# A second engine for half of each round's count copy in a one-core graph network kernel

### Which function is being tuned?

```python
agg = jax.ops.segment_sum(x[src], dst, num_segments=x.shape[0])
h = agg + x
h = jax.nn.relu(h @ W1 + b1) @ W2 + b2      # then batch norm, residual
```

### What was edited?

In rounds 0 to 51 ScalarE copies only the first bank (400 columns), and VectorE copies the second into the same staging tile. VectorE does it in its own loop right behind the one-hots of the next round. The semaphore `selection_copied` then rises by two in each of these rounds, so every wait for it counts by `copies_until`. Rounds 52 to 151 keep the single copy on ScalarE.

```diff
--- before.py
+++ after.py
@@ -124,6 +124,7 @@
 BPAIRS = UNROLL // 2
 PICK = 2 * U - 1
 EDGE_BASE = ROUNDS
+EDGE_COPIED = ROUNDS + LEAD
 EDGE_SELECTED = EDGE_BASE + 1
 AFTER_PIECE = [2, 8, 14]
 AFTER_TABLES = 20
@@ -407,6 +408,10 @@
             c0 = product_bank(i)
             return qkv3[:, i % NW, c], ps[:, c0:c0 + c.stop - c.start]
 
+        def copies_until(r):
+
+            return r + min(r, LEAD)
+
         def w3(a):
             return a.rearrange("p (w f) -> p w f", f=D)
 
@@ -602,7 +607,7 @@
 
             sp.wait_ge(sem("sums_known"), 1)
             for r in range(ROUNDS):
-                sp.wait_ge(sem("selection_copied"), r + 1)
+                sp.wait_ge(sem("selection_copied"), copies_until(r + 1))
                 sp.dma_start(sums_rows[r * P:(r + 1) * P, :], stage_u16[r % STAGES_U]).then_inc(sem(f"sums_stored{r % STAGES_U}"), 16)
                 if r == AFTER_TABLES + 10:
                     sp.wait_ge(sem("params_ready"), 5)
@@ -1238,11 +1243,27 @@
                     if r == AFTER_SUM + 3 * p:
                         residual(p)
 
+            half_regs = [v.alloc_register(f"half{i}") for i in range(LOOK)]
+
+            def second_bank(r):
+
+                if r * PER % PS == 0:
+                    v.wait_ge(sem("pieces_ready"), r * PER // PS + 1)
+                if r % LOOK == 0:
+                    v.load(half_regs, fine_half[:, r:r + LOOK])
+                if r >= STAGES_U:
+                    v.wait_ge(sem(f"sums_stored{r % STAGES_U}"), r // STAGES_U * 16)
+                v.wait_ge(sem("selected"), r + 1)
+                at = v.snap(half_regs[r % LOOK], min_val=0, max_val=2 * BANK)
+                v.tensor_copy(stage_u16[r % STAGES_U][:, BANKW:UW], ps[:, bass.DynSlice(at + BANK, BANKW)]).then_inc(sem("selection_copied"), 1)
+
             for r in range(ROUNDS):
                 if r >= PAIRS:
                     v.wait_ge(sem("selected"), r + 1 - PAIRS)
                 onehots_of(lanes16[r % PAIRS], P, fine_src, r)
                 onehots_of(places16[r % PAIRS], GW, fine_idx, r).then_inc(sem("selectors_made"), 1)
+                if 1 <= r <= LEAD:
+                    second_bank(r - 1)
                 beside_round(r)
                 w, past = divmod(r - LEAD, WROUNDS)
                 if past == 0 and w > LAG:
@@ -1654,7 +1675,7 @@
                     v.wait_ge(sem("selected"), EDGE_SELECTED + pair_of(k, j) + 1)
                     select_rows(k + 1 + ahead // BPAIRS, ahead % BPAIRS)
                 if j % 2:
-                    v.wait_ge(sem("selection_copied"), EDGE_BASE + pair_of(k, j) + 1)
+                    v.wait_ge(sem("selection_copied"), EDGE_COPIED + pair_of(k, j) + 1)
                 v.wait_ge(sem(f"landed{j % RING}"), edges_gathered(k, j))
                 v.wait_ge(sem(f"ring_in{j % RING}"), ROWS_IN + slot_uses(k, j) * 16 * U)
                 v.tensor_tensor(ring[j % RING], ring[j % RING], gath_lo[j % RING], ALU.add).then_inc(sem("e_added"), 1)
@@ -1758,8 +1779,9 @@
                     a.wait_ge(sem(f"sums_stored{r % STAGES_U}"), r // STAGES_U * 16)
                 a.wait_ge(sem("selected"), r + 1)
                 at = a.snap(half_regs[r % LOOK], min_val=0, max_val=2 * BANK)
-                a.activation(stage_u16[r % STAGES_U].rearrange("p (k c) -> p k c", k=2),
-                             ps[:, bass.DynSlice(at, 2 * BANK)].rearrange("p (k c) -> p k c", k=2)[:, :, 0:BANKW],
+                banks = 1 if r < LEAD else 2
+                a.activation(stage_u16[r % STAGES_U].rearrange("p (k c) -> p k c", k=2)[:, 0:banks, :],
+                             ps[:, bass.DynSlice(at, 2 * BANK)].rearrange("p (k c) -> p k c", k=2)[:, 0:banks, 0:BANKW],
                              ACT.Copy).then_inc(sem("selection_copied"), 1)
                 beside_round(r)
                 w, past = divmod(r - LEAD, WROUNDS)
@@ -2072,7 +2094,7 @@
                     pe.load(column_regs, fine_columns[:, r * PER:(r + LOOK) * PER])
                 pe.wait_ge(sem("selectors_made"), r + 1)
                 if r:
-                    pe.wait_ge(sem("selection_copied"), r)
+                    pe.wait_ge(sem("selection_copied"), copies_until(r))
                 for u in range(PER):
                     at = pe.snap(column_regs[r % LOOK * PER + u], min_val=0, max_val=3 * BANK + 3 * GW)
                     i = pe.matmul(ps[:, bass.DynSlice(at, GW)], lanes16[r % PAIRS][:, u * P:(u + 1) * P], places16[r % PAIRS][:, u * GW:(u + 1) * GW],
@@ -2091,7 +2113,7 @@
             multiply_blocks(NW - 1, range(NW))
             turn_window(NW - 2)
             turn_window(NW - 1)
-            pe.wait_ge(sem("selection_copied"), ROUNDS)
+            pe.wait_ge(sem("selection_copied"), copies_until(ROUNDS))
             for b, (c0, n) in enumerate(BANKS):
                 pe.wait_ge(sem("gin_sum"), NW if b >= 5 else tiles_of(b)[-1] + 1)
                 pe.matmul(ps[:, c0:c0 + n], Wt[:, W_GIN1, :], bufA[:, c0:c0 + n], start=True, stop=True).then_inc(sem("gin_mm1"), 1)
@@ -2257,7 +2279,7 @@
             def pick(pair, home):
 
                 pe.wait_ge(sem("selectors_made"), EDGE_BASE + pair + 1)
-                pe.wait_ge(sem("selection_copied"), EDGE_BASE + pair)
+                pe.wait_ge(sem("selection_copied"), EDGE_COPIED + pair)
                 for b in range(NW):
                     i = pe.matmul(ps[:, B7:B7 + D], sel_home[home][:, b * P:(b + 1) * P], h[:, b, :], start=b == 0, stop=b == NW - 1)
                 i.then_inc(sem("selected"), 1)
```

### What does the profiler show before the change?

The page is one execution under the profiler, slowest core; times in us unless marked ns, Lnnn a source line. Parts: engine busy times, 40 slices in busy tenths (PEclk is TensorE's granted clock), DMA queues, the critical chain, the costliest instruction groups (busy, mean ns, idle before and its releaser), DMA issues.

```text
span 1970.7 us, 42340 instructions
## 1 busy us (share of the span) xinstructions
PE 1666.2 (85%) x12249; PEld 1519.8 (77%) x12250; DVE 1382.4 (70%) x3115; ACT 585.9 (30%) x1339; POOL 836.3 (42%) x888
## 2 busy tenths in 40 slices
PE   4565699998579999999999967599989888888886
PEld 2333488887579999989899854589978888888885
DVE  5757688885767767686768464877777677777774
ACT  1225333333324444353434216400011111111112
POOL 1000000000377777777777301000047777777772
PEclk9565599999759778697869568799989999999998
DMA  3112455552344444454444010034534444444442
GB/s 90 60 51 74 134 168 168 168 168 61 110 125 132 130 129 133 125 134 129 132 126 121 2 58 1 0 93 142 148 90 124 119 116 117 120 122 112 123 115 65
DMA packets 190839, 213.56 MB, mean 108 GB/s; under 512 B 34397, under 2 KB 169576, under 8 KB 190728
## 3 DMA queue, kind: packets, MB, share of 16 engines
q1 hardware_dynamic: 157288, 129.19, 22.3%
q0 software_dynamic: 33440, 82.96, 15.2%
HBM read 174.21 MB, written 37.81 MB: 108 GB/s over the span
## 4 chain that ended last, share of the span: by engine, by line
PE 54%; POOL 16%; DVE 12%; issue 11%; DMA 3%; ACT 2%; DVEq 0%; POOLq 0%; ACTq 0%; SPq 0%
POOL gath L754 13%; PE ps L2169 10%; PE ps L2078 7%; PE ps L2056 7%; PE ps L2133 6%; PE ps L2251 6%; PE ps L2173 4%; PE ps L2172 3%; DMA gath<-h_rows,idx_stage 2%; DVE onehot L1201 2%; POOL gath L739 2%; POOL scratch L739 1%; PE ps L2230 1%; DVE stat L846 1%; PE ps L2223 1%
## 5 line engine op out<-in xcount | busy, mean ns | idle before, releaser
L754 POOL DMA_INDIRECT gath<-h_rows,idx_stage x385 | 373.9, 971 | 341.3 <-DMA h_rows<-h 224.3
L739 POOL DMA_INDIRECT gath<-qv_rows,idx_stage x220 | 216.0, 982 | 448.8 <-DMA qv_rows<-qkv 381.0
L2262 PE MATMUL ps<-h,scratch 128*128 128x128 f32 x2750 | 321.0, 277 | 4.3 <-DVE scratch L1636 3.9
L2262 PEld LDWEIGHTS ps<-h,scratch 128*128 128x128 f32 x2750 | 316.1, 194 | 5.4 <-DVE scratch L1636 4.8
L1636 DVE TENSOR_TENSOR scratch<-score,ps 128x3200 f32<-128x3200 f32 x55 | 191.7, 3488 | 78.5 <-PE ps L2277 75.0
L739 POOL DMA_INDIRECT scratch<-qv_rows,idx_stage x220 | 211.1, 960 | 67.5 <-issue 60.6
L1761 ACT ACTIVATE qkv<-ps 128x800 uint16 x152 | 127.2, 837 | 262.5 <-PE ps L2078 262.5
L1858 ACT ACTIVATE gath<-gath 128x512 f32<-128x512 f32 x110 | 69.1, 630 | 395.9 <-DVE gath L1660 383.6
L2133 PE MATMUL ps<-qkv,hT 128*128 x880 | 161.7, 341 | 19.8 <-DVE hT L1342 19.2
L2277 PE MATMUL ps<-onehot,gath 128*128 128x128 f32 x880 | 123.2, 289 | 62.5 <-DVE onehot L868 42.8
L2078 PE MATMUL ps<-onehot 128*128 128x100 f16 x816 | 109.5, 237 | 64.1 <-DVE onehot L1201 37.8
(11 more groups left out here) (339 smaller groups left out, 2733.1 us busy)
## 6 DMA issues: line engine op xcount, KB each, us to landing
gath<-sums_rows SPq DMA_DIRECT2D x200, 200.0 KB, 2.9
sums_rows<-qkv SPq DMA_DIRECT2D x152, 200.0 KB, 1.9
gath<-in_edge_attr SPq DMA_DIRECT2D x440, 64.0 KB
score<-dst_rows SPq DMA_DIRECT2D x110, 128.0 KB
gath<-h_rows,idx_stage POOLq DMA_INDIRECT x385
gath<-qv_rows,idx_stage POOLq DMA_INDIRECT x220
scratch<-qv_rows,idx_stage POOLq DMA_INDIRECT x220
score<-edge_src SPq DMA_DIRECT2D x55, 64.0 KB, 3.0
```

The costliest lines, as they stand in the source:

```text
L739: pool.indirect_dma_start(of_group(j)[:, u, :], None, qv_rows[:, :], bass.IndirectOffsetOnAxis(ap=idx_stage[:, j // RING, i:i + 1], axis=0 ...
L754: pool.indirect_dma_start(gath[:, i, 0:width], None, table[:, :], bass.IndirectOffsetOnAxis(ap=idx_stage[:, j // RING, i:i + 1], axis=0)). ...
L2262: i = pe.matmul(ps[:, B7:B7 + D], sel_home[home][:, b * P:(b + 1) * P], h[:, b, :], start=b == 0, stop=b == NW - 1)
```

### How fast was the old version?

| what | value |
|---|---|
| median of 3 runs | 1983.25 us (1976.39 to 1988.98) |
| the profiled execution's own time, and its span | 1972.31 us, 1970.7 us |
| busy in the span: PE, DVE, ACT, POOL | 1666.2, 1382.4, 585.9, 836.3 us |
| 60 to 250 us (190 us): busy PE, DVE, ACT | 113.26, 125.64, 71.21 us |
| 250 to 300 us: busy PE, DVE, ACT | 49.73, 41.66, 17.58 us |
| granted clock 60 to 100, 100 to 150, 150 to 200, 250 to 300 us | 0.50, 0.60, 0.53, 1.00 |

### What did the forecast say?

In the first 52 rounds either ScalarE's copy or VectorE bounds: 5 to 6 us gained, 9 to 12 us lost, 3 to 7 us longer, taken as 7. Predicted 1990 us, between 1974 and 2006 us; within 1%: 0.82.

### Faster or slower?

Slower: a run takes 2.2% more time than it did.

The changed kernel takes 2027.7 us, the median of 4 runs (2017.08 to 2048.74), beside 1979.82 us (1972.01 to 1988.98). The ratio is 1.0222 with a 95% interval of 1.0151 to 1.0293, about 44 us more, where 7 us more were forecast. The ratio leaves out the run of 2048.74 us, which ran in a slower state, and as this is also the profiled execution (span 2047.1 us), its own stretches overstate the difference somewhat.

A forecast was written before the change was run, and what follows sets the result against it.

The forecast's parts named there:

- The rounds behind 52 and the other layers don't change: Count rounds after the first 52 and all other layers: claimed unchanged, adding nothing to the forecast time.
- A light round: First 52 rounds, those waiting on ScalarE's copy: each 0.29 us shorter, 5 to 6 us over 18 to 22 rounds.
- The other rounds: First 52 rounds, where VectorE is awaited: its 0.55 us copy adds 13 to 18 us, 9 to 12 us after waits.
- the discount: First 52 rounds: a third of the 13 to 18 us loss vanishes in VectorE's waits for TensorE and ScalarE.
- More on the upper side: First 52 rounds: VectorE can't make one-hots three rounds ahead, so of 3 to 7 us longer, 7 us is taken.
- The strongest way to the other side: First 52 rounds: VectorE's copies fall nearly all into gaps, most rounds await the copy; 15 us gained, 1968 us.

### Why was the prediction wrong?

The main cause of the slowdown is not in the count rounds. **The added VectorE instructions moved VectorE's attention loop to a place in its program where VectorE stands still for 3.65 to 4.23 us at each turn, with two packets of the instruction queue starting within each wait.** In the changed kernel VectorE waits 31.2 us in 8 waits of up to 4.2 us ahead of the first instruction of the body, where before there is none, and the instruction queue carries 35 packets between 650 and 1050 us where before it carried none. The change puts 179 instructions more on VectorE ahead of that loop, and the loop's body of 316 is the same. The kernel before with 51 empty VectorE instructions ahead of that loop (each only counts up a semaphore that nobody awaits), and not one other edit, took 2015.91 us, 1.0151 times the time before (1.0086 to 1.0215), about 30 us more. With 128 empty instructions it took 1982.13 us, 0.9985 times (0.9947 to 1.0023), no difference. The changed kernel with 77 empty instructions took 1993.27 us, 1.0047 times (1.0012 to 1.0082). In the profiled executions eight turns of the loop took 446 and 447 us in the two kernels with the waits, and 398 to 412 us in the four without (the kernel before, the one with 128 empty instructions, the changed one with 77, and one in which VectorE waits as in the change but doesn't copy).

So the 44 us part into about 9 us in the rounds and about 35 us in the attention loop: 1.0222 - 1.0047 = 0.0175 of 1985 us. With the intervals of the two ratios the 35 us are good to some 15 us either way; the 30 us that 51 empty instructions cost lie within that.

The wait comes at the turn of the loop, with fetches beside it, and comes and goes with the place of the loop: there with shifts of 51 and 179, not with 0, 128 and 256. So the two shifts that stall lie 128 apart, and so do the three that don't. That fits blocks of 128 instructions, the estimate from the packets' 8,192 bytes and the 125.6 records between two of them. That the packets at the turn carry the loop's first instructions is the author's reading: the trace shows when they start and how large they are, and not what they hold. How many blocks VectorE keeps at a time, and where the loop lies in them, no run here shows.

Point by point:

- *The rounds behind 52 and the other layers don't change, a term of nothing in the sum.* This is the step that failed. Rounds 52 to 151 did not change (round 52 came 9.3 us later, the last round 9.5 us later), but the attention loop, which is another layer's, took 446 us for eight turns in place of 408 us. The prediction took code that isn't edited for code that runs the same, and left out that the edit moves VectorE's attention loop in its program, here by 179 instructions.
- *A light round, in which TensorE waits only for the copy, becomes 0.29 us shorter, 5 to 6 us in all.* A little too much. By the starts of ScalarE's copies in the two traces, 21 rounds became shorter, by 4.5 us together, 0.21 us each. VectorE's copy took 0.57 us (forecast 0.55).
- *The other rounds lose 13 to 18 us, less a third that vanishes in VectorE's own waits, so 9 to 12 us.* Close: 24 rounds became longer, by 13.8 us together, so the discount was too large. The net is 9.3 us, 7 forecast.
- *More on the upper side because VectorE loses its lead of up to three rounds.* Not so. With ScalarE's whole copy kept and VectorE only made to wait for the matmuls where the change copies (one run, 1981.03 us), round 52 came at 205.97 us, against 205.5 to 207.0 us in three kernels whose rounds are the old ones, and TensorE waited as before. VectorE had little lead to lose: before, it had itself waited only 9.3 us for a free buffer in this stretch, so it was seldom far ahead. The loss comes with the copy itself (and the reading of its address, which no run parted from it), 0.57 us more work in each round on the engine that TensorE waits for.
- *The strongest way to the other side, 1968 us if the copy bounds most of the 52 rounds and VectorE's half falls into gaps.* It didn't come: in these rounds TensorE now waited for VectorE's copy for 78.5 us and for ScalarE's for 3.8 us.

TensorE's lower clock in the attention loop is a companion, not the first cause. The mean granted clock over the eight turns (full speed is 1) was 0.79 to 0.83 in the four kernels without the waits, 0.73 in the changed kernel, and the same 0.73 with 51 empty instructions, where nothing but the place of VectorE's loop was edited. It probably makes the loss larger: 8 waits of about 3.9 us are 31 us, while in the profiled executions eight turns took 38 to 40 us more than before. TensorE was busy for 430 us in these turns in place of 397 us, and GpSimd's gathers waited longer for TensorE. Waits of GpSimd from 631 to 1079 us, before and with 51 empty instructions:

```profile
POOL scratch L739 <- PE ps L2173: 6.2, 19, 0.8
POOL gath L739 <- PE ps L2173: 5.0, 13, 0.9
```

```profile
POOL scratch L739 <- PE ps L2175: 23.9, 23, 3.1
POOL gath L739 <- PE ps L2175: 20.5, 18, 2.3
```

In the other three kernels without the waits at the turns the two come to 9 to 25 us together, and in the changed kernel to 70 us. How much of the 38 us is the clock's own was not parted.

### What carries over to other kernels?

An edit on one engine can move a later loop of that engine in its program, here by 179 instructions. Where a loop follows, compare the instruction queue's packets inside the loop and the "issue" waits ahead of the first instruction of its body before you credit or blame the edit; here 51 or 77 empty instructions, put ahead of the loop, decide over 30 to 35 us. Judge an edit against a kernel whose loop lies alike: here the edit itself cost 0.5%, and not the 2.2% that the plain comparison showed.

Splitting a copy over two engines helps where the second engine isn't the one awaited, and costs where it is: here it gained 4.5 us in 21 rounds and lost 13.8 us in 24.

### What did the runs show of the hardware that was not expected?

- A VectorE loop of 316 instructions went round with no packet on the instruction queue q14 between 650 and 1050 us in one place, and with 5 packets of 8,192 bytes a turn in another, at 3.6 to 4.2 us of standing still at each turn.
- Shifts of 0, 128 and, counting the change's own, 256 instructions were free of it; shifts of 51 and 179, which is 128 + 51, were not.
- 128 empty semaphore counts on VectorE, spread over 100 rounds, cost nothing that the times show (0.9985, 0.9947 to 1.0023).
